# Two-layer gated FFN with sign-quantised weights, one core: where the first mean is formed, the pair 1 hand-over in halves, and the queue of the first x load

### What does this kernel compute?

```python
y = einsum('bct,bcd->bdt', x, cond_weights[condition])        # per batch a 32 x 32 mix
def binary_diff(w, base):                                       # w1, w3: 1792 x 512; w2: 512 x 1792
    d = w - base
    return base + mean(abs(d)) * sign(d)
W1, W2, W3 = binary_diff(w1, m1), binary_diff(w2, m2), binary_diff(w3, m3)
out = x + (silu(y @ W1.T) * (y @ W3.T)) @ W2.T
```

### What does the change do?

The seven sums of ScalarE, and VectorE's first, are written right behind the last chunk of the difference. VectorE's last reduction takes that chunk and the eight sums in one, 264 columns in place of 256, so that the mean is a product with one column. `first_full` reads the mean from its PSUM bank; `coeff` is copied later, and the reduction over nine columns is gone. The mean's product stands two steps of k (four matmuls) later. Pair 1's signs and the second base copy on ScalarE are made in halves, the second halves behind two casts of pair 1's weights, and `first_pair` waits for them one by one. The first of four x loads is issued from ScalarE's queue, not SyncE's.

```diff
-        abs_sum = sb("abs_sum", [P, 3, CHUNKS], F32)
+        abs_sum = sb("abs_sum", [P, 3, PAIRS], F32)
+        partial = hidden[:, TILES * TOKENS:]
 # sync
-            for i in range(4):
+            for i in range(1, 4):
 # tensor, mean(gate)
                     pe.wait_ge(w1_abs_dve, CHUNKS - ACT_SUMS)
-                    pe.wait_ge(w1_abs_act, ACT_SUMS)
 # tensor, early_sign
-                        if u == 1 and half == 0 and k == KT // 2:
-                            mean(gate, CHUNKS)
+                        if u == 1 and half == 0 and k == KT - 1:
+                            mean(gate, 1)
 # tensor, first_pair
-                    if t == 0:
-                        pe.wait_ge(early_base_read, 4)
-                    else:
+                    if t == 1:
                         pe.wait_ge(first_low_ready, 3)
                         pe.wait_ge(early_gate_ready, 1)
                     for half in range(2):
+                        if t == 0:
+                            pe.wait_ge(early_base_read, 3 + half)
 # scalar
             nc.scalar.dma_start(itok[:], cond).then_inc(itok_in, 16)
+            nc.scalar.dma_start(x_in[:, 0:2, :], x_dram[:, 0:2, :]).then_inc(x_loaded[0], 16)
...
-            w1_signs(1)
-            early_read(1)
+            w1_signs(1, slice(0, UNIT))
+            early_read(1, (0,))
 ...two casts of pair 1's weights...
+            w1_signs(1, slice(UNIT, PAIR))
+            early_read(1, (1,))
 # vector, w1_absorb
-                    nc.vector.tensor_reduce(abs_sum[:, gate, c:c + 1], w1_diff[:, s], AX_X, ALU.add,
-                                            apply_absolute_value=True).then_inc(w1_abs_dve, 1)
+                    if c < CHUNKS - 1:
+                        total, parts = partial[:, c:c + 1], w1_diff[:, s]
+                    else:
+                        dve.wait_ge(w1_abs_act, ACT_SUMS)
+                        dve.wait_ge(w1_abs_dve, CHUNKS - 1 - ACT_SUMS)
+                        first = TILES * (TOKENS - UNIT) + s.start
+                        total, parts = abs_sum[:, gate, 0:1], hidden[:, first:TILES * TOKENS + CHUNKS - 1]
+                    nc.vector.tensor_reduce(total, parts, AX_X, ALU.add, apply_absolute_value=True)\
+                      .then_inc(w1_abs_dve, 1)
 # vector, coefficient(gate)
+                    nc.vector.tensor_copy(coeff[:, gate:gate + 1], psum[:, MEAN_BANK, 0:1]).then_inc(coeff_ready, 1)
 # vector, first_full
-                nc.vector.scalar_tensor_tensor(out=slot(1)[:, s], in0=sign_of(1)[:, s], scalar=coeff[:, gate:gate + 1],
+                nc.vector.scalar_tensor_tensor(out=slot(1)[:, s], in0=sign_of(1)[:, s], scalar=psum[:, MEAN_BANK, 0:1],
 # vector, order
-            coefficient(gate, CHUNKS)
             first_full(slice(0, QUAD))
             first_full(slice(QUAD, UNIT))
             first_low(slice(0, QUAD), 0)
+            first_low(slice(QUAD, UNIT), 1)
+            coefficient(gate, 1)
             first_full(slice(UNIT, PAIR))
-            first_low(slice(QUAD, UNIT), 1)
             early_gate(0)
             first_low(slice(UNIT, PAIR), 2)
```

More of the change, by code:

```diff
@@ L80, in adaln_ffn @@
         plain_w_low = sb("plain_w_low", [P, 3, PLAIN], F32R)
-        hidden = sb("hidden", [P, TILES * TOKENS], F32)
+        hidden = sb("hidden", [P, TILES * TOKENS + CHUNKS - 1], F32)
         ring = sb("ring", [P, PAIRS * PAIR], F32)
@@ L107, in adaln_ffn @@
                 for place in (hidden[:, at:at + LEFT], scratch[:, 3 * LEFT:4 * LEFT])]
-        w1_diff = hidden[:, TILES * (TOKENS - UNIT):]
+        w1_diff = hidden[:, TILES * (TOKENS - UNIT):TILES * TOKENS]
+        partial = hidden[:, TILES * TOKENS:]
         assert T_AT + 3 * PAIR <= TILES * (TOKENS - UNIT) + 2 * PAIR and at + LEFT <= TILES * (TOKENS - UNIT)
@@ L276, in adaln_ffn @@
         HIGH, LOW = (w_high, plain_w_high), (w_low, plain_w_low)
+        x_dram = x.rearrange("(g b) c t -> (b c) g t", g=GROUPS)
         block = ctx.enter_context(nc.Block())
@@ L284, in _ @@
             sp.dma_start(choices[:, n:2 * n, :], cond_w[:, n:2 * n, :]).then_inc(choices_in[1], 16)
-            x_dram = x.rearrange("(g b) c t -> (b c) g t", g=GROUPS)
-            for i in range(4):
+            for i in range(1, 4):
                 g = slice(2 * i, 2 * i + 2)
@@ L674, in early_signs, with early_read @@
                   .then_inc(early_sign_ready, 1)
-            def early_read(u):
-                for half in range(2):
+            def early_read(u, halves=(0, 1)):
+                for half in halves:
                     act.wait_ge(early_base_summed, 2 * u + half + 1)
@@ L684, in early_silu, with w1_signs @@
                 nc.scalar.activation(hidden_of(u), hidden_of(u), ACT.Silu).then_inc(early_silu_done, 1)
-            def w1_signs(j):
+            def w1_signs(j, s=slice(0, PAIR)):
                 act.wait_ge(w1_diff_ready, j + 1 if j < PAIRS - 1 else CHUNKS)
-                nc.scalar.activation(sign_of(j), w1_diff[:, j * PAIR:(j + 1) * PAIR], ACT.Sign, saturate=False)\
-                  .then_inc(w1_sign_done, 1)
+                nc.scalar.activation(sign_of(j)[:, s], w1_diff[:, j * PAIR + s.start:j * PAIR + s.stop], ACT.Sign,
+                                     saturate=False).then_inc(w1_sign_done, 1)
             def w1_abs(c):
@@ L696, in w1_abs @@
                 nc.scalar.activation(abs_of[c % 2][:, 0:s.stop - s.start], w1_diff[:, s], ACT.Abs,
-                                     accum_out=abs_sum[:, gate, c:c + 1]).then_inc(w1_abs_act, 1)
+                                     accum_out=partial[:, c:c + 1]).then_inc(w1_abs_act, 1)
             def signs(r):
@@ L944, in t_add @@
                 elif i == 2:
-                    dve.wait_ge(w1_sign_done, 1)
+                    dve.wait_ge(w1_sign_done, 2)
                     nc.vector.scalar_tensor_tensor(out=t_full(2), in0=y(B22), scalar=-1.0, in1=y(B12),
@@ L949, in t_add @@
                     dve.wait_ge(t_added, 2)
-                    dve.wait_ge(w1_sign_done, PAIRS - 2)
+                    dve.wait_ge(w1_sign_done, PAIRS - 1)
                     nc.vector.tensor_tensor(t_full(3), y(B21), t_full(1), ALU.subtract).then_inc(t_added, 1)
@@ L966, in coefficient @@
                 dve.wait_ge(mean_summed, phase + 1)
-                i = len(SEVEN) if phase == down else nth(phase * PAIRS) if phase == up else None
-                bank = psum[:, MEAN_BANK if phase == gate else AB_BANKS[i % 3], 0:parts]
+                if phase == gate:
+                    nc.vector.tensor_copy(coeff[:, gate:gate + 1], psum[:, MEAN_BANK, 0:1]).then_inc(coeff_ready, 1)
+                    dve.wait_ge(coeff_ready, 1)
+                    return
+                i = len(SEVEN) if phase == down else nth(phase * PAIRS)
+                bank = psum[:, AB_BANKS[i % 3], 0:parts]
                 nc.vector.tensor_reduce(coeff[:, phase:phase + 1], bank, AX_X, ALU.add).then_inc(coeff_ready, 1)
@@ L972, in first_full @@
             def first_full(s):
-                if s.start == 0:
-                    dve.wait_ge(w1_sign_done, 1)
-                nc.vector.scalar_tensor_tensor(out=slot(1)[:, s], in0=sign_of(1)[:, s], scalar=coeff[:, gate:gate + 1],
+                dve.wait_ge(mean_summed, 1)
+                dve.wait_ge(w1_sign_done, 1 if s.start < UNIT else 2)
+                nc.vector.scalar_tensor_tensor(out=slot(1)[:, s], in0=sign_of(1)[:, s], scalar=psum[:, MEAN_BANK, 0:1],
                                                in1=slot(1)[:, s], op0=ALU.mult, op1=ALU.add)\
@@ L986, in full @@
                 if phase == gate:
-                    dve.wait_ge(w1_sign_done, q)
+                    dve.wait_ge(w1_sign_done, q + 1)
                 else:
```

### What does the profiler show before the change?

How to read it: one execution, slowest core, us unless ns; L and a number is a source line. 1 busy time by engine, 2 the same in 40 slices (tenths; PEclk the granted TensorE clock), 3 DMA queues, 4 the chain that set the end, 5 groups by cost and what they waited for, 6 DMA issues and landing times.

```text
span 239.8 us, 2901 instructions
## 1 busy us (share of the span) xinstructions
PE 234.1 (98%) x1076; PEld 195.2 (81%) x1076; DVE 176.8 (74%) x213; ACT 135.5 (57%) x189; POOL 1.2 (0%) x5
## 2 busy tenths in 40 slices
PE   7799999999999999999999999999999999999995
PEld 7798878888887888888888888888888888888884
DVE  4988989996989679799999994887863452523054
ACT  5499888797999789985475541631513131322000
POOL 1000000000000000000000000000000000000000
PEclk9999999999999999999999999999999999999999
DMA  5999901586288946635612202110330660000045
GB/s 185 405 413 404 379 13 35 173 295 200 87 297 277 374 165 203 222 96 209 206 72 77 89 9 79 21 69 0 87 90 0 198 240 0 3 0 0 0 162 188
DMA packets 12509, 36.09 MB, mean 151 GB/s; under 512 B 1360, under 2 KB 2384, under 8 KB 12496
## 3 DMA queue, kind: packets, MB, share of 16 engines
q1 hardware_dynamic: 12352, 35.92, 42.6%
q10 hardware_dynamic: 144, 0.00, 0.0%
HBM read 33.82 MB, written 2.10 MB: 150 GB/s over the span
## 4 chain that ended last, share of the span: by engine, by line
PE 86%; DVE 5%; DMA 3%; ACT 3%; SPq 1%; issue 1%; DVEq 0%
PE psum L473 15%; PE psum L477 15%; PE psum L475 15%; PE psum L570 10%; PE psum L569 10%; PE psum L568 10%; DMA ring<-in_m 3%; DVE hidden L918 2%; PE psum L395 2%; PE psum L394 2%; PE psum L454 2%; PE psum L453 2%; PE psum L396 2%; PE psum L455 2%; DVE y_low L902 1%
## 5 line engine op out<-in xcount | busy, mean ns | idle before, releaser
L569 PE MATMUL psum<-w_low,y_high 128*128 128x512 f32 (+1 forms) x114 | 43.9, 385 | 0.0
L570 PE MATMUL psum<-w_high,y_low 128*128 128x512 f32 (+1 forms) x114 | 43.9, 385 | 0.0
L568 PE MATMUL psum<-w_high,y_high 128*128 128x512 f32 (+1 forms) x114 | 43.9, 385 | 0.0
L1065 DVE TENSOR_TENSOR y_low<-hidden,y_high 128x1024 fp32r<-128x1024 f32 x14 | 17.0, 1223 | 25.5 <-ACT y_high L771 25.3
L771 ACT CAST y_high<-hidden 128x1024 fp32r<-128x1024 f32 x14 | 14.7, 1054 | 35.0 <-PE psum L570 35.0
L473 PE MATMUL psum<-y_high,w_high 128*128 128x512 f32 x88 | 34.4, 391 | 0.0
L475 PE MATMUL psum<-y_low,w_high 128*128 128x512 f32 x88 | 34.3, 390 | 0.0
L477 PE MATMUL psum<-y_high,w_low 128*128 128x512 f32 x88 | 34.2, 389 | 0.0
L473 PE MATMUL psum<-y_high,plain_w_high 128*128 128x512 f32 x66 | 25.8, 391 | 0.0
L477 PE MATMUL psum<-y_high,plain_w_low 128*128 128x512 f32 x66 | 25.7, 389 | 0.0
L475 PE MATMUL psum<-y_low,plain_w_high 128*128 128x512 f32 x66 | 25.7, 389 | 0.0
(11 more groups left out here) (108 smaller groups left out, 402.2 us busy)
## 6 DMA issues: line engine op xcount, KB each, us to landing
ring<-in_m SPq DMA_DIRECT2D x34, 512.0 KB, 4.6
ring<-in_w SPq DMA_DIRECT2D x9, 512.0 KB, 3.8
hidden<-in_w SPq DMA_DIRECT2D x6, 512.0 KB, 12.8
scratch<-in_w SPq DMA_DIRECT2D x5, 512.0 KB, 4.1
hidden<-in_x SPq DMA_DIRECT2D x4, 512.0 KB, 6.0
scratch<-in_x SPq DMA_DIRECT2D x1, 2048.0 KB, 10.0
out<-scratch SPq DMA_DIRECT2D x7, 256.0 KB, 2.0
hidden<-in_cond_w SPq DMA_DIRECT2D x2, 128.0 KB, 2.2
```

What stands on the lines that cost most here:

```text
L568: nc.tensor.matmul(dst, h_high, w_high[:, w_set, m], start=start, stop=False, skip_group_check=part)
L569: nc.tensor.matmul(dst, h_high, w_low[:, w_set, m], start=False, stop=False, skip_group_check=part)
L570: return nc.tensor.matmul(dst, h_low, w_high[:, w_set, m], start=False, stop=stop, skip_group_check=part)
L1065: nc.vector.tensor_tensor(h_part(y_low, u), hidden_of(u).rearrange("p (h t) -> p h t", h=2), h_part(y_high, u).bitcast(F32), ALU.subtract)\
```

### How fast was the old version?

| what | before |
|---|---|
| time, median of 3 | 241.37 us (241.31 to 241.78) |
| profiled execution: its time, and its span | 241.54 us, 239.8 us |
| granted TensorE clock | 1.0 in all 40 slices |
| TensorE busy | 234.1 us (98%) |
| VectorE, ScalarE busy | 176.8 us, 135.5 us |
| TensorE waits that the view of waits lists | L368 on ScalarE's L779 1.7 us, L362 on L1106 1.1 us, L386 on L922 0.2 us |
| x loads (L288), issue to landing | 4.7 to 7.3 us |
| VectorE, last reduction of the mean (L922), 128 x 256 | 29.93 us, takes 0.42 us |
| VectorE, plain_low(3) (L1017) ends | 45.15 + 0.95 us |

### What happened to the run time?

The kernel now needs 0.97% more time.

| | before | after |
|---|---|---|
| median time | 241.43 us (241.25 to 241.78, 6 executions) | 243.93 us (242.27 to 245.43, 6 executions) |
| ratio | | 1.0097, 95% interval 1.0074 to 1.012 |
| profiled execution: time, span | 241.54 us, 239.8 us | 242.27 us, 240.2 us |

A forecast was written before the change was run, and what follows sets the result against it. The prediction took TensorE to bound the kernel and summed 241.37 - 0.3 (wait at the mean) + 0.15 (later start) = 241.2 us, with a range of 240.8 to 241.7 us.

The forecast's parts named there:

- the wait at the mean: TensorE's wait for VectorE's reductions before the mean's product: expected to go with the product four matmuls later, -0.3 us.
- a slightly later start: ScalarE issues an x load before its table load, so the copies releasing the first mixing product start later: +0.15 us.
- TensorE bounds: TensorE, busy 98% of the span, sets the end; only its mixing start and its loss around the mean count.
- The mean's own product: TensorE's product for the mean: one column in place of nine was expected to leave it about as long.
- Pair 1's first low parts come in time: VectorE's first two low parts, near 32.7 and 33.0 us, before TensorE wants them at about 33.2 us: no new wait.
- plain_low(3): Later low part on VectorE: expected to end near 46.5 us, before TensorE wants it near 47 us; thin, but holds.
- its way to end slower: x load slows the choices' second half: mixing slips 0.5 us, plain_low(3) waits 0.3 us, 241.9 us; chance of slower 0.13.

### Why was the prediction wrong?

The prediction, 241.2 us, had two terms: the wait at the mean, which goes, and a slightly later start. Measured were 243.93 us.

**The main cause.** The first of the four x loads was moved from SyncE's queue to ScalarE's. With that load alone put back, the changed kernel took 241.41 us instead of 243.93 us; with that load alone moved, the kernel before took 243.85 us instead of 241.50 us. It costs in two ways.

First, the load is now issued at 1.17 us, beside the second half of the mixing choices (1.18 us), and not behind it. That half landed after 3.2 us instead of 2.2 us, VectorE sat idle for 1.0 us ahead of its first choice, and TensorE's mixing products began at 8.27 instead of 7.42 us: +0.85 us. The delay comes and goes with the queue of the x load: 2.1 to 2.4 us to landing in the five profiles with it on SyncE's queue, 3.0 to 3.4 us in the three with it on ScalarE's. From 2 to 5 us ScalarE's queue now took 51.1% of the DMA engines' time and SyncE's 39.6%, where SyncE's had 77.6% before; that this sharing is what holds the choices back is the reading that fits. The Trainium skill, "DMA: Bandwidth & Descriptors", section "Issuing engines are not separate DMA queues", says that loads issued from different engines run on the same 16 DMA engines and interleave; the landing times here agree.

Second, TensorE then sat idle for 2.5 to 2.7 us between warm-up and mixing instead of 1.75 us. Four of the six executions show a mean granted clock of 0.986 to 0.992, with spans 1.5 to 3.1 us above the 240.2 us at full clock. The clock accounts for about that much: by estimate 0.8% of 241.8 us is 1.9 us, and 1.4% of 243.3 us is 3.4 us. In a profile of the kernel before with the x load alone moved the clock stood at 0.50, 1.2 GHz, when the mixing began after 2.5 us of idle time, and that stage took 8.61 us instead of 7.14 us. Three more warm-up products in the changed kernel, which cut the idle time to 1.79 us and left the start late, brought it to 242.51 us with clocks of 0.999 to 1.0. Three fewer in the kernel before, its start unchanged, took it from 241.50 to 242.69 us. The Trainium skill, "TensorE: Matmul & The Clock Gate", section "What's actually happening", has the array at 1.2 GHz when idle or cold and at 2.4 GHz when busy; the rows show these two levels, 0.50 behind the idle time and 1.00 again from 12 us on. But busy did not mean full pace at once: with three warm-up products fewer TensorE worked without a break from 7.37 us and stayed at half pace until 13.4 us. The length of the idle time alone doesn't decide it: after 2.69 us the clock was still up in the profile of the changed kernel, after 2.51 us it was down in that with only the x load moved. The runs with more and with fewer warm-up products changed the work ahead of the idle time together with its length. What keeps the clock up in one execution and not in the next was not found.

**Point by point.**

- *TensorE bounds; only its start and the loss at the mean can move the end.* Right that TensorE bounds the kernel, incomplete in the rest: it took TensorE's pace, and what the time holds outside the span, as fixed.
- *The wait at the mean goes, -0.3 us.* Right in kind, too small: 18.93 us became 18.48 us from the first early product to pair 1's first one, -0.45 us. The mean's own product also became cheaper without a wait ahead of it: from its start to the next matmul's it took 0.15 us instead of 0.25 us (0.14 us with nine columns too, where only the x load was moved). A late start also removes the wait without the mean's part: the kernel before with only the x load moved went without it, and so did the one with three warm-up products fewer (18.49 us from the first early product to pair 1's first one in both). So in the changed kernel, which starts late, the 0.45 us would have come without the mean's part. And with the mean's part alone the wait was still there in one profiled execution, whose loads came later.
- *Pair 1's first low parts come in time, and plain_low(3), a later low part of the weights on VectorE, stays ahead.* Right: TensorE waited for neither; plain_low(3) ended at 46.96 us, and TensorE, 60 matmuls of 0.2275 us after 33.89 us, wanted it at 47.5 us.
- *The start slips by 0.15 us, because ScalarE issues a load ahead of its table load.* This is the step that failed: it took ScalarE's copies alone for what sets the start, where VectorE's choices, which follow them, also wait for the second half of the load. ScalarE's first copy slipped by 0.09 us, and that was hidden. The slip that counts was the choices' landing, 1.0 us, and 0.85 us of it reached TensorE. The prediction had this as its way to end slower, with 0.5 us for it and 0.3 us for a wait at plain_low(3) that never came, 241.9 us in all, and gave it little weight (0.13 for slower by over 0.2%). The profile had warned: VectorE's first choice, at 3.67 us, came only 0.3 us after the landing (1.18 us + 2.2 us), so there was little room for a later one.
- *No term for the clock.* The longer idle time was not asked what it does to TensorE's pace. In the median it cost about 1.6 us: 243.93 less the 242.3 us of the two executions at full clock.
- *No term outside the span.* With the x load put back the span fell by 0.4 us (239.7 to 239.3 us) and the time by only 0.1 us, because the time above the span rose from 1.80 to 2.13 us. The part on the mean alone raised it too (2.12 us); the halves alone (1.78 us) and the x load alone (1.80 us) did not. What in the mean's part does it stays open.

The sum as it came out: 241.43 + 0.85 (start) - 0.45 (mean) + 0.33 (outside the span) = 242.2 us at full clock, where 242.3 us were measured, and the 1.6 us of lowered clock on top of these give the median.

### What carries over to other kernels?

Before a load is moved to a second queue to start earlier, ask what it will run beside: a small load that gates the first work (128 KB here) lost 1.0 us to a 512 KB load that no engine was waiting for. Where warm-up products hold TensorE's clock up for the first real work, a delay of that work can cost twice, its own length and the clock (here 0.85 us in all, and 1.5 to 3.1 us more in four of six executions), so it is worth trying to lengthen the warm-up with the delay. When a kernel's executions spread over 1% where they agreed within 0.3% before, one profile at full clock doesn't explain the median: compare the clock of every execution, then look for a profile that caught the lowered one.

### What did the hardware show that was not expected?

- The clock rises at different times in different executions of the same warm-up: 13 products took 4.54 us in the profile of the changed kernel, whose trace has the rise at 3.9 us, and 5.92 us in the one with the x load put back, which has it at 7.2 us.
- The profile's granted clock read 1.00 for a stretch at half pace (21 matmuls in 4 us, and 20 in 2 us later): the trace's first record, a rise at 13.4 us, fits the pace, and ahead of it the view shows 1.00 for want of a record. The mean clock of an execution therefore leaves such a stretch out: with ten warm-up products three executions took about 244 us at 0.999 to 1.0.
- On the second chip even the kernel before spread from 241.08 to 243.49 us, and one of its executions had a clock of 0.991, so the lowered clock occurs without the change too, if rarely (one of 19 there, none of 19 on the first chip).
- The part of the change on the mean moved the time above the span by 0.33 us: it lies between 2.07 and 2.18 us in all 30 executions of the kernels with it, and between 1.74 and 1.85 us in those without.
